# Exchanging rotary partners between partitions by DMA in two attentions of a three-layer kernel

**Profiler page.** The page is one execution under the profiler, slowest core; times in us unless marked ns, Lnnn a source line. Parts: engine busy times, 40 slices in busy tenths (PEclk is TensorE's granted clock), DMA queues, the critical chain, the costliest instruction groups (busy, mean ns, idle before and its releaser), DMA issues.

```text
span 355.8 us, 7744 instructions; the slowest of 8 cores (352.5 to 355.8 us)
## 1 busy us (share of the span) xinstructions
PE 326.4 (92%) x2656; PEld 283.5 (80%) x2656; DVE 291.7 (82%) x819; ACT 263.0 (74%) x738; POOL 189.0 (53%) x276
## 2 busy tenths in 40 slices
PE   8768889899999999999998899799999999999996
PEld 7556657688788898987888788577788878999995
DVE  4997997968487999898789658979995738799895
ACT  3857987868958787763655757588887785789893
POOL 2445897998373433031347753479999726211100
PEclk9988989999999999999999999899999999999999
DMA  6920661012600000000000000000000000000000
GB/s 147 240 80 26 197 193 31 0 32 62 199 2 0 3 1 2 0 4 0 2 0 2 2 2 0 2 1 2 3 0 3 2 0 2 1 2 3 15 3 15
DMA packets 8918, 11.37 MB, mean 32 GB/s; under 512 B 1456, under 2 KB 6448, under 8 KB 8752
## 3 DMA queue, kind: packets, MB, share of 16 engines
q1 hardware_dynamic: 8880, 10.88, 10.9%
HBM read 10.62 MB, written 0.26 MB: 31 GB/s over the span
## 4 chain that ended last, share of the span: by engine, by line
PE 48%; DVE 26%; POOL 14%; ACT 7%; issue 4%; DMA 1%; SPq 0%; DVEq 0%; POOLq 0%
POOL G L596 8%; PE scores L941 7%; PE bank L941 5%; PE bank L972 5%; PE bank L1157 5%; POOL E L553 4%; PE transposes L1157 4%; PE transposes L941 4%; PE scores L1148 4%; DVE gated L1609 4%; DVE V L1605 3%; PE transposes L1016 3%; PE scores L1002 3%; PE bank L1029 2%; DVE E L1476 2%
## 5 line engine op out<-in xcount | busy, mean ns | idle before, releaser
L596 POOL TENSOR_SCALAR G<-G,rinv 128x128 f32<-128x128 f32 (+1 forms) x128 | 66.0, 532 | 5.2 <-DVE rinv L1486 5.2
L553 POOL TENSOR_TENSOR E<-E 128x512 f32<-128x512 f32 x34 | 44.6, 1312 | 38.1 <-DVE E L1479 21.1
L1609 DVE TENSOR_TENSOR gated<-V,gated 128x256 fp32r<-128x256 f32 x128 | 61.3, 484 | 0.0
L734 ACT ACTIVATE G<-scores,negm 128x128 f32<-128x128 f32 (+1 forms) x128 | 52.1, 422 | 12.4 <-DVE negm L1492 12.0
L613 POOL TENSOR_SCALAR gated<-V 128x256 fp32r<-128x256 f32 x30 | 14.9, 498 | 74.4 <-DVE V L1605 71.2
L1605 DVE TENSOR_TENSOR V<-V,scores 128x256 f32<-128x256 f32 x124 | 51.0, 412 | 3.0 <-PE scores L1148 1.2
L824 ACT ACTIVATE gated<-V 128x256 fp32r<-128x256 f32 x98 | 40.4, 413 | 15.4 <-DVE V L1605 15.1
L809 ACT ACTIVATE V<-scores,c_cols 128x256 f32<-128x256 f32 x86 | 39.8, 470 | 7.6 <-PE scores L941 5.9
L1148 PE MATMUL scores<-gates,sel 128*128 128x256 f32 x124 | 37.9, 309 | 6.5 <-DVE V L1605 6.3
L1002 PE MATMUL scores<-E 64*128 64x128 f32 x384 | 31.3, 297 | 2.5 <-POOL E L553 2.5
L1157 PE MATMUL transposes<-gated,hi_rew 128*128 128x256 f32 x124 | 32.7, 285 | 0.0
(11 more groups left out here) (316 smaller groups left out, 1017.7 us busy)
## 6 DMA issues: line engine op xcount, KB each, us to landing
C<-in_rew SPq DMA_DIRECT2D x8, 256.0 KB, 6.2
E<-in_rew SPq DMA_DIRECT2D x4, 256.0 KB, 3.2
c_decay<-in_decay SPq DMA_DIRECT2D x1, 1024.0 KB, 7.3
G<-in_wv SPq DMA_DIRECT2D x2, 256.0 KB, 5.4
c_ow<-in_ow SPq DMA_DIRECT2D x1, 512.0 KB, 5.2
c_rwo<-in_rwo SPq DMA_DIRECT2D x1, 512.0 KB, 8.5
N<-in_rew SPq DMA_DIRECT2D x2, 256.0 KB, 2.7
E<-in_rwv SPq DMA_DIRECT2D x2, 256.0 KB, 4.8
```

The lines of the kernel that those rows point to most:

```text
L553: pool.tensor_tensor(dst, dst, swapped, ALU.add).then_inc(qk_rot.sem, 1)
L596: last = pool.tensor_scalar(w, w, rinv[:, n % NPB, q, h:h + 1], 1.0, ALU.mult, ALU.mult)
L734: last = act.activation(prob[:, u % NPB, h, a:b], S[u % 2][:, h, a:b], ACT.Exp, bias=negm[:, u % 2, q, h:h + 1], accum_out=rsum[:, u % NPB ...
L1609: dve.tensor_tensor(gated_lo(e), hsb[e % NH], gated_hi(e).bitcast(F32), ALU.subtract)\
```

**Old kernel.**

| what | before |
|---|---|
| time, median of 3 runs | 358.66 us (357.9 to 380.54) |
| time of the profiled execution | 357.62 us |
| its span, slowest core (all cores) | 355.8 us (352.5 to 355.8) |
| busy: TensorE, VectorE, ScalarE, GpSimd | 92%, 82%, 74%, 53% |
| chain that ended last: PE, DVE, POOL, ACT | 48%, 26%, 14%, 7% |
| one shuffle in the chain at 232 to 250 us (L1476, L1464) | 0.73 to 0.75 us |
| six transposes of one unit in the chain at 242.4 us (L1016) | 0.87 us |

**Computes.**

```python
def _rope(x, theta):
    ...
    x1, x2 = (x[..., 0::2], x[..., 1::2])
    return jnp.concatenate([x1 * cos - x2 * sin, x1 * sin + x2 * cos], axis=-1)
...
q = _rope(q, theta)
k = _rope(k, theta)
scores = jnp.einsum('bhqd,bhkd->bhqk', q, k) * scale
...
attn = jax.nn.softmax(scores, axis=-1)
ctx = jnp.einsum('bhqk,bhkd->bhqd', attn, v)
...
x = x + 0.5 * _L0_ffn_ref(_layernorm(x, axis=-1), ...)
x = x + _L0_attn_ref(_layernorm(x, axis=-1), ...)
x = x + 0.5 * _L0_ffn_ref(_layernorm(x, axis=-1), ...)
```

**Change tried.** Units from the sixth on in the first attention, and from the second on in the other, exchange partners by two DMA transfers within SBUF, one that writes the even partitions and one that writes the odd ones, 64 partitions x 2 KB each. VectorE multiplies the tile by the sines into a tile of its own (`turn_tile`) first, then by the cosines, and GpSimd subtracts what has arrived. In the first attention ScalarE issues the transfers, one iteration after the pair's projection; in the second SyncE does. All pairs but the first three, and two more in the first attention, are now read out of PSUM by VectorE. The output projection's weight is loaded after the first six pieces of the stream, and the retention's constants after the retention's weights.

```diff
@@ -62,7 +62,8 @@
 NH = 16
 PAIRS = 14
 QKS = 3
-BY_ACT = {FFN0: (3, 4, 6, 8, 10), FFN1: tuple(range(4, UNITS, 2))}
+DMA_FROM = {FFN0: 5, FFN1: 1}
+BY_ACT = {FFN0: (3, 4), FFN1: ()}
 
 
 class Signal:
...
@@ -250,7 +251,7 @@
         e_tile = [E_[:, k * T:(k + 1) * T] for k in range(8)]
         two = lambda ap: ap.rearrange("p (c s) -> p c s", c=2)
 
-        qk_tile, swap_tile = e_tile[0:QKS], e_tile[QKS:QKS + 2]
+        qk_tile, swap_tile, turn_tile = e_tile[0:QKS], e_tile[QKS:QKS + 2], e_tile[6:8]
 
         rqk_tile = e_tile
         rswap_tile = e_tile[RET_EARLY:2 * RET_EARLY] + [G[:, (u % 2) * T:(u % 2 + 1) * T] for u in range(RET_EARLY, RUNITS)]
...
@@ -368,10 +369,13 @@
 
         v_acc, v_out = signal("v_acc", 2 * TT, 2 * TT), signal("v_out", 2 * TT, 2 * TT)
         qk_acc = signal("qk_acc", UNITS, RUNITS)
+        by_dma = lambda layer, u: layer != RET and u >= DMA_FROM[layer]
+        s_swapped = [sem(f"s_swapped{j}") for j in range(2)]
         reads = lambda layer, by: sum(by_act(layer, u) == by for u in range(RUNITS if layer == RET else UNITS))
         qk_read_act = Signal(sem("qk_read_act"), [reads(layer, True) for layer in range(3)])
-        qk_read_dve = Signal(sem("qk_read_dve"), [reads(layer, False) for layer in range(3)])
-        qk_swap, qk_mul, qk_rot = signal("qk_swap", UNITS, RUNITS), signal("qk_mul", UNITS, RUNITS), signal("qk_rot", UNITS, RUNITS)
+        qk_read_dve = signal("qk_read_dve", 0, RUNITS)
+        qk_swap, qk_mul, qk_rot = Signal(sem("qk_swap"), [DMA_FROM[FFN0], RUNITS, DMA_FROM[FFN1]]), signal("qk_mul", UNITS, RUNITS), signal("qk_rot", UNITS, RUNITS)
+        qk_cos = signal("qk_cos", UNITS)
         s_acc = signal("s_acc", UNITS, RUNITS)
         mx, p_exp, p_inv, p_norm = signal("mx", UNITS), signal("p_exp", UNITS), signal("p_inv", UNITS), signal("p_norm", UNITS)
         pt, pt_out = signal("pt", UNITS), signal("pt_out", UNITS)
...
@@ -399,9 +403,24 @@
 
         def qk_read(layer, u):
 
+            if layer != RET and not by_act(layer, u):
+                return qk_cos.sem, qk_cos.at(layer, u + 1)
             by = by_act(layer, u)
             signal_ = qk_read_act if by else qk_read_dve
             return signal_.sem, signal_.at(layer, sum(by_act(layer, n) == by for n in range(u + 1)))
+
+        def swapped_by_dma(layer, u):
+
+            before = sum(by_dma(l, n) for l in range(layer) for n in range(UNITS) if n % 2 == u % 2)
+            return s_swapped[u % 2], 32 * (before + sum(by_dma(layer, n) for n in range(u + 1) if n % 2 == u % 2))
+
+        def swap_pairs(engine, layer, u):
+
+            engine.wait_ge(qk_mul.sem, qk_mul.at(layer, u + 1))
+            if u >= 2:
+                engine.wait_ge(qk_rot.sem, qk_rot.at(layer, u - 1))
+            for odd in range(2):
+                engine.dma_start(swap_tile[u % 2][odd::2, :], turn_tile[u % 2][1 - odd::2, :]).then_inc(s_swapped[u % 2], 16)
 
         def high_done(layer, e):
 
...
@@ -475,7 +494,7 @@
 
         block = ctx.enter_context(nc.Block())
 
-        late = ("ow", "decay", "rcos", "rsin", "rwo")
+        late = ("rcos", "rsin", "decay", "rwo")
         small_consts = [(W[n][:, :], n) for n in ("g1row", "g2row", "obrow", "rbrow")] + \
             [(sel_in, "sel"), (b2x, "b2x")]
 
...
@@ -500,19 +519,27 @@
             for n, _, _ in SMALL_WEIGHTS:
                 sp.dma_start(raw[n], ins[n]).then_inc(s_weight["small"], 16)
 
-            for c, (n, a, b) in enumerate(STREAM):
-                if c == C_PIECES - 2:
-                    for m in late:
-                        sp.dma_start(W[m][:, :], ins[m]).then_inc(s_late, 16)
+            def stream(c):
+                n, a, b = STREAM[c]
                 before = [k for k in range(c) if SLOT_OF[k] == SLOT_OF[c]]
                 if before:
                     sp.wait_ge(*low_at(STREAM[before[-1]]))
                 sp.dma_start(raw_of(STREAM[c]), like_raw(STREAM[c], ins[n][:, a:b])).then_inc(s_stream[SLOT_OF[c]], 16)
 
+            for c in range(SLOTS):
+                stream(c)
+            sp.dma_start(W["ow"][:, :], ins["ow"]).then_inc(s_ow, 16)
+            for c in range(SLOTS, len(STREAM)):
+                stream(c)
+
             sp.wait_ge(s_acc.sem, s_acc.at(FFN0, UNITS))
             sp.wait_ge(*low_at(STREAM[[c for c in range(len(STREAM)) if SLOT_OF[c] == C_SLOTS][-1]]))
             for n, a, b in RETAINING:
                 sp.dma_start(raw_of((n, a, b)), ins[n][:, a:b]).then_inc(s_weight["ret"], 16)
+            for m in late:
+                sp.dma_start(W[m][:, :], ins[m]).then_inc(s_late, 16)
+            for u in range(DMA_FROM[FFN1], UNITS):
+                swap_pairs(sp, FFN1, u)
             for g in range(CB):
                 sp.wait_ge(x_new.sem, x_new.at(FFN1, g + 1))
                 sp.dma_start(out_v[:, slots_of[g], :], xout[:, slots_of[g], :]).then_inc(s_out, 16)
...
@@ -549,6 +576,11 @@
             def rotated(layer, u):
 
                 dst, swapped = (rqk_tile[u], rswap_tile[u]) if layer == RET else (qk_tile[u % QKS], swap_tile[u % 2])
+                if by_dma(layer, u):
+                    pool.wait_ge(qk_cos.sem, qk_cos.at(layer, u + 1))
+                    pool.wait_ge(*swapped_by_dma(layer, u))
+                    pool.tensor_tensor(dst, dst, swapped, ALU.subtract).then_inc(qk_rot.sem, 1)
+                    return
                 pool.wait_ge(qk_mul.sem, qk_mul.at(layer, u + 1))
                 pool.tensor_tensor(dst, dst, swapped, ALU.add).then_inc(qk_rot.sem, 1)
 
...
@@ -787,6 +819,10 @@
                         values(layer, 3)
                     if u == 0:
                         high_part(layer, 0, 1, col("g1"))
+                    if layer == FFN0:
+                        for n in (made_beside(u - 1) if u else []):
+                            if by_dma(layer, n):
+                                swap_pairs(act, layer, n)
                     if u == POST_Z:
                         high_part(layer, 1, 0, col("g2"))
                         probabilities_out(layer, UNITS - LAG)
...
@@ -1085,7 +1121,7 @@
                     if u == OUT_AT:
                         pe.wait_ge(*qk_read(layer, UNITS - 2))
                         if layer == FFN0:
-                            pe.wait_ge(s_late, 16 * len(late))
+                            pe.wait_ge(s_ow, 16)
                         pe.wait_ge(c_out.sem, c_out.at(layer, HP))
                         output(layer, 0, 0, HP)
                     if u == LAST_PAIR + 1:
...
@@ -1239,6 +1275,7 @@
                     transposed(FFN1, 0, 0)
 
             def retention():
+                pe.wait_ge(s_late, 16 * len(late))
                 pair(RET, RET_EARLY)
                 result_turned_back(FFN0, 1)
                 for u in range(RET_EARLY + 1, RHP):
...
@@ -1438,6 +1475,8 @@
             def rotate_step(u, i):
 
                 tile, swapped = rqk_tile[u], rswap_tile[u]
+                if (u, i) == (0, 1):
+                    dve.wait_ge(s_late, 16 * len(late))
                 if i == 0:
                     dve.wait_ge(qk_acc.sem, qk_acc.at(RET, u + 1))
                     dve.stream_shuffle(swapped, qk_ps(RET, u), swap).then_inc(qk_swap.sem, 1)
...
@@ -1450,32 +1489,34 @@
             def rotate(layer, u):
 
                 tile, swapped = qk_tile[u % QKS], swap_tile[u % 2]
-                if u >= 2:
+                if u >= 2 and not by_dma(layer, u):
                     dve.wait_ge(qk_rot.sem, qk_rot.at(layer, u - 1))
                 if layer == RET:
                     for i in range(3):
                         rotate_step(u, i)
                     return
+                turn = turn_tile[u % 2]
+                if by_dma(layer, u) and u >= 2 and by_dma(layer, u - 2):
+                    dve.wait_ge(*swapped_by_dma(layer, u - 2))
                 if not by_act(layer, u):
 
                     hp = unit(u)[1]
-                    ps, tile, swapped = two(qk_ps(layer, u)), two(tile), two(swapped)
+                    ps = two(qk_ps(layer, u))
                     dve.wait_ge(qk_acc.sem, qk_acc.at(layer, u + 1))
-                    dve.stream_shuffle(swap_tile[u % 2], qk_ps(layer, u), swap).then_inc(qk_swap.sem, 1)
-                    for c, bias in enumerate((qbh[:, hp:hp + 1], col("kb", hp))):
-                        last = dve.scalar_tensor_tensor(out=tile[:, c, :], in0=ps[:, c, :], scalar=bias, in1=cosT[:, :],
-                                                        op0=ALU.add, op1=ALU.mult)
-                    last.then_inc(qk_read_dve.sem, 1)
-                    dve.wait_ge(qk_swap.sem, qk_swap.at(layer, u + 1))
-                    for c, bias in enumerate((qbh[:, HP + hp:HP + hp + 1], col("kbs", hp))):
-                        last = dve.scalar_tensor_tensor(out=swapped[:, c, :], in0=swapped[:, c, :], scalar=bias, in1=sinT[:, :],
-                                                        op0=ALU.add, op1=ALU.mult)
-                    last.then_inc(qk_mul.sem, 1)
```

(13 more changed lines are left out.)

**Estimate beforehand.** GpSimd was taken as full in both attentions, TensorE nearly so in the second. 358.7 + 4 (first attention) - 1.5 (second attention's entry), with some loss of clock, gave about 361 us, 8 times in 10 between 351 and 370.

**Effect.** Slower: a run takes 2.1% more time than it did.

The changed kernel takes 365.99 us (364.78 to 366.74) against 358.43 us before, a ratio of 1.0207 with a 95% interval of 1.0188 to 1.0226: slower beyond doubt, though the interval does not settle whether by more or less than 2%. Ratios are taken over fast runs alone, and one of the four runs of before, at 380.54 us, was a slow one. The profiled execution of after took 363.4 us on its slowest core, core 5 (359.5 to 363.4 over the cores). Of the chain that ended last, transfers now hold 8% where they held 1%, and GpSimd 9% where it held 14%.

What follows compares the result with a forecast made beforehand.

Steps and rivals of the forecast that it cites:

- eleven pairs reckoned alike: First attention: each exchanged pair's unit takes 4.35 us against 4.0, over eleven units +4 us.
- The term for the first attention: First attention: exchange by ScalarE's transfers, issued in order one unit later, adds +4 us over eleven units.
- The loss of clock: Whole kernel: some loss of clock was added to the sum, without a size of its own.
- The two-unit loop through ScalarE: First attention: transposes, copies, transfer, add and scalings take 8.7 us for two units, 4.35 us each against 4.0.
- four scalings 4 x 0.53 us: Both attentions: GpSimd's four scalings per unit remain after the change, at 2.1 us.
- What bounds the stretch: Both attentions: GpSimd is full, about 4.0 us a unit in the first, 3.2 in the second; TensorE nearly full there.
- The second attention: Entry of the second attention: two shuffles on the chain are relieved, gaining about 1.5 us.
- a transfer of 2.1 us there costs near nothing: Second attention: a transfer of about 2.5 us grows the three-unit loop by 0.6 us, at most 0.2 a unit.
- The constants moved behind save nothing: Load order: moving the constants behind saves nothing, as no wait there ended on a transfer.
- The way to the other side: Both attentions: exchange inside the slack, scalings at their shortest, 0.3 us a unit gained over 26 units, 350 us; faster 0.14.

**Why the prediction had the right side and too small a size.**

**Main cause.** The loss comes from the place of the transfers in ScalarE's program order in the first attention. There ScalarE issued them one iteration after the pair's projection, behind its wait for TensorE's transposes, the copies of transposes and context, and a weight's copy. With the same transfers moved to the top of ScalarE's iteration the kernel took 358.01 us, with them behind the copies and ahead of the weight alone 366.06 us, and as changed 365.99 us against 358.43 us before. So the wait for TensorE's results and the two copies of them ahead of the issue make the difference of 8.0 us; the weight's place makes none on balance. The Trainium skill's page DMA: Bandwidth & Descriptors, section Rules for kernel authors, advises to issue a transfer early, compute, and wait late, so that the fixed cost overlaps; the runs agree, 358.01 us issued early against 365.99 us issued late.

**The step that failed: eleven pairs reckoned alike.** The forecast gave all eleven exchanged pairs of the first attention the same 0.35 us. The last pair is projected two units ahead of its scores, not three, and was issued one unit ahead. Between the last two units' scores 8.4 us passed instead of 3.5, which is +4.9 us, 14 times the share reckoned for it. With this pair alone put back on VectorE's shuffle the kernel took 360.81 us; with this pair alone exchanged it took 362.14 us, 5.1 us above the 357.08 us of the kernel with no exchange in the first attention. The term for the first attention was forecast at +4 us and measured 8.9 us, 365.99 less 357.08.

**The loss of clock: named in the forecast, without a number.** While TensorE waited for the last pair it stood still from 89.0 to 92.7 us on the slowest core, and from 93 to 99 us its granted clock was 0.50, 1.2 GHz, where it was 1.00 before the change. With the last pair alone exchanged, the two cores whose clock fell there longest took 141.3 and 141.4 us from the first attention's last scores to the second's first, and the other six 137.6 to 138.1 us. So on the slowest cores the low clock behind the wait cost about as much, 3.7 us, as the wait between the last two units' scores, 3.2 us. With the last pair shuffled the clock stayed at 1.00 there on every core.

**The two-unit loop through ScalarE: the loop is there, but its sum does not explain the loss.** Transposes, copies, transfer, add and scalings were forecast at 8.7 us for two units, against 4.0 us a unit before. But over units 5 to 14 the kernel before took 39.4 us for nine units, 4.4 us each, so a loop of 8.7 us would have cost nothing there. The chain of waits after the change shows the loop at 9.2 us at one place, and units 5 to 14 took 41.9 us, 2.5 us more. In that loop are two terms that the sum left out, ScalarE's issue of 0.47 us and a weight's low half of 1.68 us on GpSimd. Its transfer took 2.1 us there, but 3.1 us at 76.33 us beside a weight load; the forecast of 2.5 us went by a 128 KB store of 1.9 us and by 2.7 us, the quickest of the 256 KB loads, whose medians were 2.7 to 6.2 us. Nor were four scalings 4 x 0.53 us: two of a unit's four are 128 x 256, and in the second attention of the kernel before they took longer,

```profile
L596 POOL TENSOR_SCALAR G<-G,rinv 128x256 f32<-128x256 f32 x20 | 12.6, 629 | 0.0
```

so 2.3 us, and 1.6 us in the loop after the change. That ten pairs cost 3.7 us (360.81 less 357.08), where ten shares of 0.35 us make 3.5, is therefore luck in good part.

**What bounds the stretch: right as counted, not as what sets the pace.** The forecast took GpSimd to be full in both attentions, 16.00 of 16 us, and TensorE nearly so in the second. After the change GpSimd is busy for 12.53 and 13.29 us of 16 and TensorE still for 15.87 in the second. There the sixteen units took 56.4 us after 56.1, so GpSimd's work was not what kept them from being faster. The forecast's 3.2 and 4.0 us a unit are a window divided by the units counted in it, and one of its 22 instructions in the first is weight work, not two; by the scores a unit took 3.7 and 4.4 us.

**The second attention: forecast -1.5 us, measured -1.0 us.** With only that exchange and the new order of the loads the kernel took 357.08 us, 0.3% less than before (interval 0.1% to 0.5%). The gain lies mostly ahead of the second attention's scores, 0.8 us, where the chain of waits holds one shuffle instead of three. Its sixteen units took the same 56 us. There GpSimd was relieved by far more than was thought, its 128 x 128 scalings from 530 to 371 ns, but TensorE was nearly full, 15.87 of 16 us, and GpSimd only waited for transfers instead: 10.3 us in 43 us. That a transfer of 2.1 us there costs near nothing with three iterations of lead was forecast and held.

**The constants moved behind save nothing: held**, as far as the first attention goes: the kernel with the new order of loads and no exchange there has units 5 to 14 in 39.0 us against 39.4. No run has the new order alone.

**The way to the other side.** The forecast named an exchange that lands inside the slack, with 350 us. Issued at the top of the iteration and without the last pair the kernel took 355.58 us, 0.7% less than before, and GpSimd still waited 6.7 us for transfers in the first attention. What kept the rest is not shown; in the second attention TensorE was nearly full before and after.

What stays open: how the 4.9 us of the last pair divide between its short lead and the weight loads beside it. Even issued at the top it cost 2.4 us, 358.01 less 355.58, and its transfer took 3.60 us there; no run took the loads away.

**What to carry to other kernels.**

A transfer that replaces an engine's work is priced by the instant at which it can be issued, and on an engine that also computes this is set by every wait in front of it in program order; read that order first. Where a pipeline gives most items three steps of lead, price the first and the last by themselves. Take the pace that a loop is compared with from instants some units apart, not from a window divided by the units in it. Relief on a full engine was worth nothing here where its neighbour, TensorE, was full as well.

**What the runs showed of the hardware.**

- GpSimd's scalings of 128 x 128 fell from 530 to 371 ns and the add stayed at 1.27 us, when VectorE's multiplies with two SBUF operands gave way to ones that read PSUM and one SBUF operand. The Trainium skill's GPSIMD Engine Reference, section 1. Specifications, says that GpSimd's SBUF interfaces are shared with VectorE and contend with VectorE instructions that have two SBUF inputs; the scalings agree, but the add does not show it, and no run parts this from the shuffles that went at the same time.
- A half exchange of 128 KB within SBUF landed in 2.1 us in the median in the second attention, where no weight loads ran, and in 2.1 us in the first where none was in flight either (at 63.08 us). At other places of the first, beside weight loads of 256 KB, it took 3.1 to 4.8 us.
- On ScalarE one issue stands in the records with 0.47 us at the least and 0.55 us in the median of the 22 in the changed kernel, partly beside a running activation.
- TensorE's granted clock fell to 0.50, 1.2 GHz, after TensorE had waited for the last pair, and stayed there while it was busy again, for 6 us on one core (93 to 99 us). It did not fall after each such wait: in the kernel that exchanges the last pair alone it fell on core 2 and stayed at 1.00 on core 1, with waits of 1.63 and 1.94 us for the pair's add.
